# The upper 64 context features of two groups of token tiles on the two row halves of TensorE

## The edit

The 13 token tiles are split into a lower group (tiles 0 to 6) and an upper one (7 to 12). Chunk 1 of both groups lies in one tile, `cT_low`: the lower group on partitions 0 to 63, the upper one on 64 to 127. The weights of chunk 1 are copied once, by a DMA, to partitions 64 to 127 as well, and the zero rows are gone.

- Keys: a step `sc_k` makes chunk 0 of two pieces into two banks, and a step `sc_ks` adds chunk 1 of both, each matmul on one row half (64 rows by 128 columns). The pieces are 4 and 4 tiles, then 3 and 2.
- Values: a step `c_v` makes two tiles of each group, chunk 0 on all rows, then chunk 1 on the two row halves in turn. There are four such steps where there were seven.
- Turning chunk 1 goes by ordinary matmuls with the identity on two column halves (128 rows by 64 columns), so that the two groups land on the two partition halves. VectorE scales these in two steps (three instructions) where there were four.

The number of key and value banks that ScalarE copies stays at 15 for an element. The core of the diff:

```diff
     for k in range(PIECES):
         put(stats_at + 0.7 * k, "sc_stats", k)
         put(norm_at + 0.7 * k, "sc_norm", k)
-        for ch in range(C):
-            put(norm_at + 0.9 + 0.7 * k + 0.3 * ch, "sc_T", ch * PIECES + k)
+        put(norm_at + 0.9 + 0.7 * k, "sc_T", k)
+        if k % 2:
+            put(norm_at + 1.2 + 0.7 * k, "sc_T", PIECES + k // 2)
     tail = list(TAIL)
-    keys = [("sc_k", 0)] + [step for step in tail if step[0] == "sc_k"]
+    keys = [step for step in tail if step[0] in ("sc_k", "sc_ks")]
     if kind == FIRST:
-        tail = [step for step in tail if step[0] != "sc_k"]
+        tail = [step for step in tail if step not in keys]
         for k, (name, i) in enumerate(keys):
             put(keys_at + 0.01 * k, name, i)
-    else:
...
+PIECES, PART, LOW, UPPER = 4, 4, DC - P, CT // 2 + 1
+PIECE = [(0, 4), (UPPER, UPPER + 4), (4, UPPER), (UPPER + 4, CT)]
...
-OPENING = [("s_load",), ("s_stats",), ("l_stats",), ("c_v", 0), ("c_v", 1), ("c_v", 2), ("c_v", 3), ("s_norm",), ("s_T",),
-           ("c_v", 4), ("l_norm",), ("s_q", 0), ("x_base",), ("load",), ("l_T",), ("s_q", 1), ("s_rest", 0), ("l_q",),
-           ("s_rest", 1), ("s_parts", 0), ("s_parts", 1), ("l_qss",), ("l_qp",), ("l_k", 0), ("l_sq", 0), ("l_k", 1), ("c_v", 5),
-           ("l_v", 0), ("l_ss", 0), ("l_v", 1), ("l_ss", 1), ("l_sq", 1), ("l_qn",), ("s_v", 0), ("l_qT",), ("l_ss", 2),
-           ("c_v", 6)]
+OPENING = [("s_load",), ("s_stats",), ("l_stats",), ("c_v", 0), ("c_v", 1), ("c_v", 2), ("s_norm",), ("s_T",),
+           ("l_norm",), ("s_q", 0), ("x_base",), ("load",), ("l_T",), ("s_q", 1), ("s_rest", 0), ("l_q",),
+           ("s_rest", 1), ("s_parts", 0), ("s_parts", 1), ("l_qss",), ("l_qp",), ("l_k", 0), ("l_sq", 0), ("l_k", 1),
+           ("l_v", 0), ("l_ss", 0), ("l_v", 1), ("l_ss", 1), ("l_sq", 1), ("l_qn",), ("s_v", 0), ("l_qT",), ("c_v", 3),
+           ("l_ss", 2)]
 BESIDE_FIRST = [("l_ss", 3), ("s_v", 1)]
 units = lambda first, last: [("s_scores", i) for i in range(first, last + 1)]
-TAIL = [*units(16, 16), ("x_sums", 32), *units(17, 17), ("x_sums", 33), *units(18, 18), ("sc_k", 4), *units(19, 19),
-        ("x_head", 1), *units(20, 20), ("s_sums", 1), *units(21, 21), ("x_T",), ("s_head", 1), *units(22, 22), ("x_out",),
-        ("r_stats",), *units(23, 24), ("sc_k", 5), *units(25, 26), ("r_norm",), *units(27, 29), ("sc_k", 3), ("sc_k", 7),
+TAIL = [*units(16, 16), ("x_sums", 32), *units(17, 17), ("x_sums", 33), *units(18, 18), ("sc_k", 1), ("sc_ks", 1),
+        *units(19, 19), ("x_head", 1), *units(20, 20), ("s_sums", 1), *units(21, 21), ("x_T",), ("s_head", 1),
+        *units(22, 22), ("x_out",), ("r_stats",), *units(23, 26), ("r_norm",), *units(27, 29), ("sc_k", 0), ("sc_ks", 0),
         ("r_T",), *units(30, 31), ("r_logits",), ("r_best",), ("s_sums", 2), *units(32, 39), ("r_places",),
-        ("s_head", 2), ("r_slots",), ("s_sums", 3), ("sc_k", 1), ("s_head", 3), ("sc_k", 6), ("s_outT",), ("sc_k", 2),
-        ("s_out",)]
-
+        ("s_head", 2), ("r_slots",), ("s_sums", 3), ("sc_k", 3), ("sc_ks", 3), ("s_head", 3), ("sc_k", 2), ("s_outT",),
+        ("sc_ks", 2), ("s_out",)]
...
-SCORES = {"x_scores": 2, "s_scores": 1, "sc_k": 1, "c_v": 1, "l_k": 1, "l_v": 1}
-PIECES = 4
-PART = -(-CT // PIECES)
+SCORES = {"x_scores": 2, "s_scores": 1, "sc_k": 0, "sc_ks": 2, **{("c_v", i): 2 if i < PIECES - 1 else 1 for i in range(PIECES)}, "l_k": 1, "l_v": 1}
...
+def values_of(i):
+
+    return [(t0, min(t0 + 2, end)) for t0, end in ((2 * i, UPPER), (UPPER + 2 * i, CT)) if t0 < end]
 
...
-        cb = sb("cb", [P, CT, D])
-        cT = sb("cT", [P, C, SCP])
+        cb = sb("cb", [P, CT, DC])
+        raw_space = sb("raw_space", [P, 4 * D + 4 * D + 4 * DC])
+        cT = raw_space[:, 0:SCP]
+        cT_low = raw_space[:, SCP:SCP + UPPER * P]
...
-            LOADS.append((ln_x[0:DC - P, 1, i:i + 1], v[P:DC, :]))
+            for lo in range(0, P, LOW):
+                LOADS.append((ln_x[lo:lo + LOW, 1, i:i + 1], v[P:DC, :]))
...
+            act.wait_ge(sems["weight_copied"], sum(len(chunks(w)) for _, _, w, _ in TURNED))
+            act.dma_start(xwcT[LOW:P, 1, :], xwcT[0:LOW, 1, :]).then_inc(sems["weights_doubled"], 16)
...
+                    elif name == "sc_ks":
+                        ch, m = divmod(i, 2)
                         act.wait_ge(s_ready.sem, s_ready.at(sec, ready))
+                        for n, (t0, t1) in enumerate(PIECE[2 * m:2 * m + 2]):
+                            nc.scalar.activation(xk[:, ch, t0 * P:t1 * P], SX(k - 2 + n)[:, 0:(t1 - t0) * P], ACT.Copy
+                                                 ).then_inc(s_done.sem, 1)
...
-                        pe.wait_ge(normed["c"].sem, normed["c"].of(sec.s, k + 1))
+                        pe.wait_ge(normed["c"].sem, normed["c"].of(sec.s, 2 * k + 2 if ch else k + 1))
                         dst = bank()
-                        for t in range(k * PART, min((k + 1) * PART, CT)):
-                            last = turn(dst[:, (t - k * PART) * P:(t - k * PART + 1) * P], cb[:, t, ch * P:(ch + 1) * P],
-                                        ident[:])
-                        last.then_inc(g_ready.sem, 1)
+                        if ch == 0:
+                            t0, t1 = PIECE[k]
+                            for t in range(t0, t1):
+                                last = turn(dst[:, (t - t0) * P:(t - t0 + 1) * P], cb[:, t, 0:P], ident[:])
+                            last.then_inc(g_ready.sem, 1)
+                        else:
+                            both = PIECE[2 * k:2 * k + 2]
+                            for u in range(PART):
+                                for up, (t0, t1) in enumerate(both):
+                                    if t0 + u < t1:
+                                        lo = up * LOW
+                                        last = mm(dst[lo:lo + LOW, u * P:(u + 1) * P], cb[:, t0 + u, P:DC], ident[:],
+                                                  start=True, stop=True, tile_position=(0, lo), skip_group_check=True)
+                                        if t0 + u == t1 - 1:
+                                            last.then_inc(g_ready.sem, 1)
                     elif name == "sc_k":
-                        ch, n = divmod(i, PIECES)
-                        whole("sc_T", PIECES + n)
-                        to_features(xwcT, ch * P, cT[:, :, n * S:min((n + 1) * S, SCP)], P, min(S, SCP - n * S), **to_act)
+                        ch, m = divmod(i, 2)
+                        whole("sc_T", PIECES + m)
+                        keys_to = [sbank(), sbank()]
+                        s[0] -= 2
+                        for to, (t0, t1) in zip(keys_to, PIECE[2 * m:2 * m + 2]):
+                            mm(to[:, 0:(t1 - t0) * P], xwcT[:, 0, ch * P:(ch + 1) * P], cT[:, t0 * P:t1 * P], start=True,
+                               stop=False, skip_group_check=True)
+                    elif name == "sc_ks":
+                        ch, m = divmod(i, 2)
+                        if sec.kind == FIRST:
+                            pe.wait_ge(sems["weights_doubled"], 16)
+                        s[0] += 2
+                        for up, (t0, t1) in enumerate(PIECE[2 * m:2 * m + 2]):
+                            lo, at_, w = up * LOW, m * PART * P, (t1 - t0) * P
+                            mm(keys_to[up][:, 0:w], xwcT[lo:lo + LOW, 1, ch * P:(ch + 1) * P],
+                               cT_low[lo:lo + LOW, at_:at_ + w], start=False, stop=True, tile_position=(lo, 0),
+                               skip_group_check=True).then_inc(s_ready.sem, 1)
                     elif name == "c_v":
-                        to_tokens(xwcT, D, cT, min(2 * i + 2, CT), first=2 * i, **to_act)
+                        pairs = values_of(i)
+                        to = [sbank() for _ in pairs]
+                        for dst, (t0, t1) in zip(to, pairs):
+                            for t in range(t0, t1):
+                                mm(dst[:, (t - t0) * D:(t - t0 + 1) * D], cT[:, t * P:(t + 1) * P], xwcT[:, 0, D:2 * D],
+                                   start=t == t0, stop=False, skip_group_check=True)
+                        for u in range(2):
+                            for up, (t0, t1) in enumerate(pairs):
+                                if t0 + u < t1:
+                                    lo, at_ = up * LOW, (2 * i + u) * P
+                                    last = mm(to[up][:, u * D:(u + 1) * D], cT_low[lo:lo + LOW, at_:at_ + P],
+                                              xwcT[lo:lo + LOW, 1, D:2 * D], start=False, stop=True,
+                                              tile_position=(lo, 0), skip_group_check=True)
+                                    if t0 + u == t1 - 1:
+                                        last.then_inc(s_ready.sem, 1)
...
                         ch, k = divmod(i, PIECES)
-                        w = (min((k + 1) * PART, CT) - k * PART) * P
```

(104 more changed lines are left out.)

## What the kernel has to compute

```python
x = x + self_attn(layernorm(x))                      # 8 x 512 x 256
x = x + cross_attn(ctx_768, layernorm(x), mask, ...)
x = x + moe(layernorm(x))                            # 8 experts, top 2, 256 -> 1024 -> 256

# in cross_attn, for each of 8 elements; context x is 1601 x 192, latents are 512 x 256
xn = layernorm(x, ln_x_g, ln_x_b)
ln = layernorm(latents, ln_l_g, ln_l_b)
kv = concatenate([xn @ Wkv.T, ln @ Wlkv.T], axis=1)  # Wkv is 512 x 192: contraction over 192 features
k, v = kv[..., :256], kv[..., 256:]
qn = rmsnorm(q, qn_g) * SCALE; kn = rmsnorm(k, kn_g) # per head
out = softmax(mask(qn @ kn.T)) @ v
```

## Where the time went without the edit

| | before |
|---|---|
| median of 3 runs | 1991.86 us (1991.42 to 1993.33) |
| profiled execution | 1992.61 us, span 1990.9 us |
| mean granted TensorE clock | 0.955 of full |
| TensorE matmul (PE) busy | 1818.3 us, 91% of the span |
| VectorE (DVE) busy | 1129.7 us, 57% |
| ScalarE (ACT) busy | 782.1 us, 39% |
| GpSimd (POOL) busy | 391.0 us, 20% |

### Its profile

How to read it: one execution, slowest core, us unless ns; L and a number is a source line. 1 busy time by engine, 2 the same in 40 slices (tenths; PEclk the granted TensorE clock), 3 DMA queues, 4 the chain that set the end, 5 groups by cost and what they waited for, 6 DMA issues and landing times. The chain is left out here.

```text
span 1990.9 us, 29443 instructions
## 1 busy us (share of the span) xinstructions
PE 1818.3 (91%) x11426; PEld 1005.5 (51%) x11426; DVE 1129.7 (57%) x2408; ACT 782.1 (39%) x1210; POOL 391.0 (20%) x404
## 2 busy tenths in 40 slices
PE   3778999999999999999999999999999839999997
PEld 2336335534643554356335634653464426776866
DVE  6636874697579657856884697569645620201111
ACT  1033563455245525543553356345526403122030
POOL 1003201500330033004201500240033010322304
PEclk8779999999999999999999999999999859999999
DMA  7304001400140022004001500140000032332422
GB/s 256 76 12 131 2 2 44 131 1 2 44 131 2 22 78 76 2 22 140 14 2 35 139 1 2 32 131 2 1 19 1 12 127 81 74 91 63 99 55 32
DMA packets 101259, 108.70 MB, mean 55 GB/s; under 512 B 9111, under 2 KB 95969, under 8 KB 101128
## 3 DMA queue, kind: packets, MB, share of 16 engines
q1 hardware_dynamic: 87232, 87.07, 14.9%
q0 software_dynamic: 9984, 12.75, 3.6%
q10 hardware_dynamic: 3920, 7.19, 1.0%
HBM read 70.85 MB, written 38.34 MB: 55 GB/s over the span
## 5 line engine op out<-in xcount | busy, mean ns | idle before, releaser
L621 ACT ACTIVATE pr_x<-psum,key_bias,k_inv 128x512 f32<-128x512 f32 x416 | 299.9, 773 | 205.3 <-PE psum L884 204.8
L1160 DVE TENSOR_TENSOR xn_x<-xn_x,pr_x 128x1024 f32<-128x1024 f32 x240 | 292.1, 1217 | 32.4 <-ACT pr_x L621 29.9
L884 PE MATMUL psum<-qT,xk 64*64 64x512 f32 x2176 | 293.3, 611 | 2.0 <-DVE sumT_x L1165 1.6
L895 PE MATMUL psum<-pr_x,xv 64*64 64x512 f32 x2176 | 284.1, 592 | 0.0
L605 ACT ACTIVATE pr_s<-psum 128x512 f32<-128x512 f32 x320 | 174.1, 610 | 189.7 <-PE psum L747 102.8
L1035 DVE TENSOR_REDUCE nmax<-psum 128x1 f32<-128x512 f32 (+3 forms) x512 | 219.8, 485 | 35.8 <-PE psum L747 25.9
L1413 DVE TENSOR_TENSOR oe<-psum,b 128x512 f32<-128x512 f32 x24 | 16.6, 692 | 275.1 <-PE psum L1367 275.1
L1318 ACT ACTIVATE hT<-psum,b 128x384 f32<-128x384 f32 x128 | 74.4, 581 | 237.6 <-PE psum L1355 237.6
L1355 PE MATMUL psum<-xeT,w 128*128 128x384 f32 x512 | 166.6, 488 | 0.0
L1367 PE MATMUL psum<-w,hT 128*128 128x256 f32 x768 | 166.4, 379 | 0.0
L1367 PEld LDWEIGHTS psum<-w,hT 128*128 128x128 f32 x768 | 146.0, 190 | 20.7
(11 more groups left out here) (224 smaller groups left out, 2438.2 us busy)
## 6 DMA issues: line engine op xcount, KB each, us to landing
w<-in_L_ffn_w SPq DMA_DIRECT2D x16, 1024.0 KB, 9.8
parts<-pr_s SPq DMA_DIRECT2D x48, 256.0 KB, 4.1
q_stack<-parts SPq DMA_DIRECT2D x48, 256.0 KB, 4.7
k_stack<-parts SPq DMA_DIRECT2D x48, 256.0 KB, 4.8
cb<-in_ctx SPq DMA_DIRECT2D x8, 1152.0 KB
xe<-expert_in SPq DMA_DIRECT2D x8, 792.0 KB, 6.3
expert_in<-xn_x ACTq DMA_DIRECT2D x12, 512.0 KB, 8.8
xn_s<-in_x SPq DMA_DIRECT2D x8, 512.0 KB, 4.7
```

What stands on the lines that cost most here:

```text
L621: nc.scalar.activation(pr_x[:, (2 * i + hh) % NPX, :], SX(k - 2 + hh), ACT.Exp, bias=bias, scale=k_inv[:, j * XH + h:j * XH + h + 1]).then ...
L884: mm(dst[to:to + XD, :], xk[lo:lo + XD, hp, j * P + to:j * P + to + XD], qT[lo:lo + XD, hp, :], start=True, stop=True, tile_position=(lo, to),
L895: mm(SUMS[rt][to:to + XD, :], xv[lo:lo + XD, j, 2 * hp + hh, :], pr_x[lo:lo + XD, (2 * i + hh) % NPX, :], start=j == 0, stop=j == KT - 1, ...
L1160: V.tensor_tensor(added, both_heads(i - 1) if j == 1 else added, both_heads(i), ALU.add).then_inc(tiles_added.sem, 1)
```

## On the chip

About level: a run takes 0.46% less time than it did.

| | before | after |
|---|---|---|
| median | 1991.05 us (1986.70 to 1993.33, 6 runs) | 1981.99 us (1975.77 to 1983.55, 6 runs) |
| ratio | | 0.9954, 95% interval 0.9936 to 0.9973 |
| profiled execution | 1992.61 us, span 1990.9 us | 1975.77 us, span 1974.0 us |
| PE busy | 1818.3 us | 1801.2 us |
| DVE, ACT busy | 1129.7, 782.1 us | 1114.0, 777.4 us |

The kernel is 9 us faster, where 33 us were forecast. The profiled execution after the change is the quickest of its six, so its span flatters the change: of the 16.9 us between the two spans 4.3 us lie behind the last cross sum, where nothing was changed.

The account below looks back on a forecast made before the run. TensorE was taken to set the pace: of the second chunks' 98.6 us, perfect pairing saves 45 us, overheads leave 41 to 17 us, taken as 33 us net, from 1991.05 us to 1959 us, range 1938 to 1982 us.

Parts of the forecast that it names:

- The way, and what bounds it: Key and value matmuls: TensorE sets the pace, ScalarE waits for it; faster by over 0.2% at chance 0.88.
- Turning the context: Turning chunk 1 of the context, about half of 35.3 us: twice the records, two at a time, neutral within some 8 us.
- The price of pairing: Chunk 1 matmuls on row halves: 8% more for keys, 53% for values, so 53 us become 57 to 81 us.
- perfect pairing: Second chunks of keys and values, about 98.6 us: paired without overhead they leave 53 us and save 45 us.
- 33 us net: Whole kernel: the saving taken from the 41 to 17 us left after pairing overheads, giving 1959 us.
- Most of what leaves TensorE leaves the span: Key and value matmuls: next to no idle time ahead of them, so time leaving TensorE should mostly leave the span.
- A few waits in the tail: Tail: copies of two banks come together behind both, which may cost a few waits; no size given.
- The slower side that was named: Row halves run one after another: nothing of 98.6 us saved, turning grows about 18 us, about 2012 us; slower at chance 0.06.

## Afterwards

### Why the prediction was right about the way and wrong about the size

The terms first: an opening is the part of a section from the end of the last output projection to the first cross-attention score, with all the value steps in it; a tail is the part behind the last cross-attention sum, with the key steps; a low stretch is a short stretch in which the granted clock is 0.5, that is 1.2 GHz.

**The way, and what bounds it: right.** The prediction held that TensorE sets the pace where keys and values are made, and that the row halves run side by side. With chunk 1 put back on all 128 rows in the same order of steps the kernel took 1994.5 us, against 1982.0 us with row halves, and 1.38 us less of TensorE time in the value steps made an opening 1.34 us shorter. Turning the context stayed neutral, at 35.8 us after and 35.3 us before.

**The price of pairing: mis-sized, the first step that failed.** The prediction took the price as a share of each pair, 8% to 53%, from matmuls on four parts of the array; that left 41 to 17 us of the 45 us that perfect pairing would bring, and it settled on 33 us net. It is a price per change of array shape: four pairs of 256 columns take 0.86 us, what four full records take, and 0.20 us over; eight full records behind them take 1.92 us in place of 1.73 us, and eight behind other full-row matmuls 1.82 us. With the value steps split so that each has one batch of row halves more, the same matmuls took 1.20 us more in an opening, 0.20 us for each of six more changes, and the kernel 1989.4 us. The change has eight such batches for every context, four for values and four for keys, with two to eight records in each. An estimate from these rows: 8 contexts x 8 batches x 0.3 to 0.4 us are 19 to 26 us out of the 45 us that perfect pairing would bring, which leaves 19 to 26 us. The stages agree: where the number of low stretches is alike, pairing made an opening 1.34 us and a tail 1.1 to 1.8 us shorter, 17 to 22 us in seven sections. The Trainium skill, TensorEngine Tiling (Array Packing), section Tiling Modes, says that changing the tiling mode drains TensorE. The trace agrees in that each change has a price, 0.20 us.

**"Most of what leaves TensorE leaves the span": wrong for the opening, the second step that failed.** It holds only while the order of steps stays, and pairing needs another order, for which the prediction set nothing but a few waits in the tail. The value steps became shorter by 1.38 us (from 6.90 + 1.73 + 1.73 + 1.04 = 11.40 us to 8.86 + 1.16 = 10.02 us), but an opening only by 0.39 us. A step of two tiles from each group can't be split over the places where single steps had stood: before, a value step filled the time in which VectorE copies the turned input, and now the query projection waits 0.94 us there and the sums of the keys' squares 0.60 us; a wait of 0.89 us for VectorE further on is gone. The new order with chunk 1 on full rows made the opening 0.95 us longer than before, and the kernel 3.1 us slower. With one value step put behind the turning, the opening fell from 38.45 to 37.59 us and the kernel to 1965.7 us, though 6 us of those 16 are all that the openings account for; another 8.5 us lie in the tails of that run's trace, which hold 10 low stretches where the changed kernel's hold 16.

**"A few waits in the tail": right.** A key step, which needs two free score banks and stands behind seven score units, waited 0.57 us for ScalarE in each of seven tails; put between the score units it did not wait, and tails with a like number of low stretches took 0.2 to 0.6 us less.

**The clock: not in the prediction at all.** Four tails of seven have a low stretch 5 to 6 us behind the last cross-attention sum, which no tail has before, nor with chunk 1 on full rows; such a tail has three low stretches and takes 50.5 to 50.8 us, against 48.45 us with two. In all the seven tails hold 16 low stretches, against 13 before, and those with full rows ten, one of them of twice the length. What places the stretch isn't settled: the same work has it in one tail and not in the next, a second trace of the changed kernel has four again, and moving the key pair left four of seven.

**The main cause of the outcome** is the price of the changes of array shape: every batch of row-half matmuls pays 0.20 us on the way out and 0.09 to 0.20 us on the way in, some 19 to 26 us in the whole kernel, so that pairing brought 17 to 22 us at a like number of low stretches, and 12.5 us in the measured times (1994.5 - 1982.0), where 33 us net were forecast. The order of steps that pairing needs then cost 3.1 us of it (1994.5 us against 1991.4 us before, a ratio of 1.0021, 1.0004 to 1.0037). The difference is the 9 us measured. At a like number of low stretches the order cost 0.9 to 1.4 us in each section, 6 to 10 us in seven. That the rest between 17 to 22 us and 12.5 us lies in the low stretches is argued from their number in single traces and not shown by a run that holds them fixed.

The slower side that was named, row halves one after another at 2012 us, did not come about: within a batch a pair costs 0.216 us, what one full record costs.

### What to carry to other kernels

Packing two half-height matmuls into the array pays by the length of the batch: at 0.4 us for going in and coming back, a batch of four pairs of 256 columns saves 0.86 us and gives up to 0.4 us of it back, and one of a pair or two saves next to nothing, so gather them into few long batches. Price such a change by start-to-start times on both sides of the batch, as the busy time of its group doesn't show what the next batch pays. And when steps are merged to make pairs, look for the waits that the single steps had been filling: moving one merged step here took 0.86 us out of an opening, twice the 0.39 us that the whole change had brought there.

### What the runs showed of the hardware that had not been expected

- A change between full rows and row halves costs 0.20 us (four half-row records 0.63 us for 0.43 us, four full-row ones 1.06 us for 0.86 us). Within a batch a pair of 64 x 128 matmuls costs what one full record does, 0.216 us at 256 columns: eight half-row records take 1.06 us and four take 0.63 us, 0.43 us for two pairs more.
- Runs of one program spread with its clock, though not by its mean alone: the first six of the changed kernel took 1975.8 and 1977.4 us at a mean granted clock of 0.959, and 1981.6 to 1983.6 us at 0.953 to 0.955, but of twelve more, 1974.8 to 1990.9 us, one took 1974.8 us at 0.955 and another 1984.0 us at 0.955. Tails with the same work take 337.0 us in all with 10 low stretches and 345.5 us with 16, so most of a difference of 10 us between two kernels can lie there.
